# Column attention with dilated convolutions: the first attended tile is loaded inside the rows stage, and the projection stages start one slot later

## The chip, the cores and the metric

The kernel runs on one core of one Trainium2 chip. The metric is the device time of one execution in microseconds (us). The time before is 4375.47 us, the median of 3 runs (4375.22 to 4397.48).

## The reference

The input x is 8 images of 256 channels, 160 by 160 pixels, float32. Three 1x1 convolutions give q, k and v with 32 channels each; each column of an image (a fixed w) attends over its 160 rows; three dilated 3x3 convolutions of v are the values that are attended; a last 1x1 convolution from 96 to 256 channels, with the input added, gives the output. Cut to what matters:

```python
q = prelu(bn(conv1x1(feature, q_w)));  k = ...;  val = ...
qr = q.transpose(0, 3, 2, 1).reshape(B * W, H, IC)
kr = k.transpose(0, 3, 1, 2).reshape(B * W, IC, H)
att = softmax(qr @ kr, axis=-1)
for w, d in ((d1_w, 1), (d2_w, 3), (d3_w, 5)):
    t = relu(bn(dconv(val, w, d))).transpose(0, 3, 1, 2).reshape(B * W, H, IC)
    branches.append(att @ t)
res = concatenate(branches, axis=0).reshape(B, W, H, 3 * IC).transpose(0, 3, 2, 1)
out = prelu(bn(conv1x1(res, o_w)) + feature, o_alpha)
```

The branches are concatenated along the batch and then reshaped, so the 96 channels of one output image (a target) are made of attended values of several source images. They go through a buffer in HBM, `attended`. Target 3k mod 8 can be made as soon as the images that it reads are done, which is why the output work lags the attention by three images.

## The kernel before

**An image.** For each of the 8 source images PE (the matmul engine) runs a rows stage: 32 slabs of 5 rows of x (800 KB each by the profile's count) come through a ring of RING = 4 buffers, and `qkv_unit` turns two slabs into q, k and v. `load_slab(b, n)` on SP's queue waits until slab n - 4 has been used. Then comes a prologue (first scores and the first convolutions) and then NBAT = 10 slots, t = 0 to 9, each for a batch of 4 columns in each of the four groups of 40 columns. A slot holds on PE, in order: `attend(t, 0)`, `scores(t+1, 0)`, `attend(t, 1)`, `scores(t+1, 1)`, then one convolution (odd t up to 7) or two (even t up to 6); slot 8 has no convolution, slot 9 neither convolution nor scores.

**Projection stages.** During images 3 to 7 (k = 0 to 4) the output of one target per image is made too, as NST = 32 stages s, ten rows of one half of the channels each. `SLOTST[t]` says how many stages slot t holds and `FIRST[t]` is the first of them. On PE stages come after the slot's first convolution; in an even slot up to 6 the second convolution follows the first stage, in an odd slot nothing stands between the stages. Each stage is 24 matmuls as the profile counts them (L368). DVE then adds bias and x (`residual`, L607) and makes the negative part (L612), POOL adds that (`finish`, L276), SP stores the result (`store_out`, L197) and loads x for stage s + 4 into the same ring buffer (`load_x`, L192) once the store has landed. The ring is the same four buffers that the slabs of the rows stage use.

**Tiles of attended values.** A target's stages read `zc`, one buffer that holds a tile of 40 rows: stages 0 to 7, 8 to 15, 16 to 23, 24 to 31. `load_tile` (L188) is four DMAs of 600 KB on SP's queue, made of 5120 pieces of 480 bytes. The tile for stages 8 to 15 can be loaded only when stage 7 has read the old one, and in SP's program it stands right behind `store_out` of stage 7:

```python
store_out(k, s, s % RING)
if s % TST == TST - 1 and s + 1 < NST:
    sp.wait_ge(pr_done, k * NST + (s + 2))
    load_tile(k, s // TST + 1, 0)
if s + RING < NST:
    sp.wait_ge(z_out[s % RING], ...)
    load_x(k, s + RING, s % RING)
```

PE waits ahead of stages 0, 8, 16 and 24 for the tile (`zc_in[0]`). The queues of all engines are written out by hand and run in order. After image 7 a tail makes the last three targets with two tile buffers and eight x buffers; the change does not touch it.

Of the kernel before, what the change touches and what calls it, by code (L numbers as in the profile page):

```python
# [26 lines left out]
SLABS = H // R5  # L27
# [6 lines left out]
NBAT = WG // BATCH  # L34
NSB = NBAT // 2
# [5 lines left out]
NST = KT * (H // ROWS)  # L41
NTILE = H // TROWS
STAGE = ROWS * W
CH = 3 * TROWS
SLOTST = (3, 2, 3, 4, 4, 3, 3, 2, 4, 4)
LEAD = 3
TRING = 8

# [7 lines left out]
def build(nc, x, wqkv_d, wconv_d, wout_d, bn_row, bn_col, alpha, out):  # L56
# [7 lines left out]
    with ExitStack() as ctx:  # L64
# [67 lines left out]
        o_out = sem("o_out")  # L132
# [32 lines left out]
        @block.sync  # L165
        def _(sp):
            sp.dma_start(prm[:, :, 0:NPR], to_all_partitions(bn_row)).then_inc(params_in, 16)
            sp.dma_start(prm[:, :, NPR:NP], bn_col).then_inc(params_in, 16)  # L168
            sp.dma_start(alphas[:, :], to_all_partitions(alpha)).then_inc(params_in, 16)
            for n in range(3):  # L170
                sp.dma_start(wqkv[:, :, n, :], wqkv_d[n].rearrange("(t p) o -> p t o", p=128)).then_inc(weights_in, 16)
            for g in range(G):
                sp.dma_start(wconv[IC * g:IC * g + IC], wconv_d).then_inc(weights_in, 16)
                sp.dma_start(wout[IC * g:IC * g + IC], wout_d).then_inc(weights_in, 16)
            sp.wait_ge(cleared, 2)

            def load_slab(b, n):
                i = n % RING
                sp.wait_ge(slab_done, b * SLABS + (n + 1))
                sp.dma_start(ring[:, i, PAD:PAD + KT * R5 * W].rearrange("p (t n) -> p t n", t=KT),  # L180
                             x_rows[b, :, :, n * (R5 * W):(n + 1) * (R5 * W)]).then_inc(xa_in[i], 16)

            def load_tile(k, n, m):
                for g in range(G):
                    rows = bass.AP(tensor=att.tensor,
                                   offset=att.offset + target_of(k) * (3 * PIX) + (WG * g * (3 * H) + CH * n),
                                   ap=[[ND * B * PIX, IC], [3 * H, WG], [1, CH]])
                    sp.dma_start(zc_tiles[m][IC * g:IC * g + IC], rows).then_inc(zc_in[m], 16)  # L188

            def load_x(k, s, i):  # L190
                y, f = s // KT, s % KT
                sp.dma_start(z_ring[i], x_rows[target_of(k), :, f, y * STAGE:(y + 1) * STAGE]).then_inc(xr_in[i], 16)  # L192

            def store_out(k, s, i):
                y, f = s // KT, s % KT
                sp.wait_ge(z_done, k * NST + s + 3)
                sp.dma_start(out_rows[target_of(k), :, f, y * STAGE:(y + 1) * STAGE], z_ring[i]).then_inc(z_out[i], 16)  # L197

            def loads_of_rows(b):
                for n in range(SLABS):  # L200
                    load_slab(b, n)

            with sp.Fori(0, LEAD) as b:
                loads_of_rows(b)

            with sp.Fori(0, LATE) as k:
                b = k + LEAD
                for i in range(RING):
                    sp.wait_ge(z_out[i], k * (COL_USES * 16) + 16)
                loads_of_rows(b)  # L210
                sp.wait_ge(o_out, b * (NBAT * 96) + 48)
                sp.wait_ge(pr_done, k * NST + 1)
                load_tile(k, 0, 0)
                for i in range(RING):
                    sp.wait_ge(slab_done, b * SLABS + (SLABS + i + 1))
                    load_x(k, i, i)
                for t in range(NBAT):
                    for s in range(FIRST[t], FIRST[t] + SLOTST[t]):
# [5 lines that stand above are left out]
                            sp.wait_ge(z_out[s % RING], k * (COL_USES * 16) + (s // RING * 16 + 32))  # L224
                            load_x(k, s + RING, s % RING)

            sp.wait_ge(o_out, B * (NBAT * 96) + 48)
            for i in range(RING):
                sp.wait_ge(z_out[i], LATE * (COL_USES * 16) + 16)
            with sp.Fori(0, LEAD) as kt:  # L230
                k = kt + LATE
                for n in (0, 1):
                    sp.wait_ge(pr_done, k * NST + (1 if n == 0 else 1))
                    load_tile(k, n, n % 2)
                for s in range(TRING):
                    i = s % TRING
                    sp.wait_ge(z_out[i], kt * (TAIL_USES * 16) + ((LATE * COL_USES if i < RING else 0) * 16 + 16))
                    load_x(k, s, i)
                for s in range(NST):
                    if s % TST == TST - 1 and s // TST + 2 < NTILE:  # L240
                        sp.wait_ge(pr_done, k * NST + (s + 2))
                        load_tile(k, s // TST + 2, (s // TST) % 2)
                    if s + TRING < NST:
                        i = s % TRING
                        sp.wait_ge(z_out[i], kt * (TAIL_USES * 16) + ((LATE * COL_USES if i < RING else 0) * 16 + s // TRING * 16 + 32))
                        load_x(k, s + TRING, i)
            for i in range(TRING):
                sp.wait_ge(z_out[i], ((LATE * COL_USES if i < RING else 0) + LEAD * TAIL_USES) * 16 + 16)
# [52 lines left out]
        def _(pe):  # L301
# [70 lines left out]
            def image(b, k=None):  # L372
# [36 lines left out]
                for t in range(NBAT):  # L409
                    n, u, odd = t + 1, t // 2 + 1, t % 2  # L410
                    s0, ns = FIRST[t], SLOTST[t] if k is not None else 0
                    before = (t - 1) // 2 + 1


                    if t == 0:
                        conv_evicted(0, 2)
                    elif k is not None:
                        project_evicted(s0 - 2)
                    elif t == NBAT - 1:
                        attend_evicted(t - 1, 1)  # L420
                    elif odd:
                        conv_evicted(before, 0)
                    else:
                        scores_evicted(t, 1)
# [4 lines left out]
                    if n < NBAT:  # L429
                        if t == 0:  # L430
                            conv_evicted(0, 2)
                        elif k is not None:
                            project_evicted(s0 - 1)
                        else:
                            conv_evicted(before, 1 if odd else 2)
                        scores(n, 0, next_set())

                    if n < NBAT:
                        attend_evicted(t, 0)
                    elif k is not None:  # L440
                        project_evicted(s0 - 1)
                    else:
                        scores_evicted(t, 1)
# [64 lines left out]
        def _(dve):  # L508
# [105 lines left out]
            def image(b, k=None):  # L614
# [24 lines left out]
                for t in range(NBAT):  # L639
# [14 lines left out]
                            turn(b, n, 1, gp)  # L654
                    if u < NSB:
                        next_set()
                    for i in range(SLOTST[t] if k is not None else 0):
                        s = FIRST[t] + i
                        residual(k, s, s % RING, k * (COL_USES * 16) + (s // RING * 16 + 32), next_set())
                        if i == 0 and u < NSB and not odd:  # L660
                            next_set()
                    if k is None and u < NSB and not odd:
                        next_set()

            with dve.Fori(0, LEAD) as b:
# [10 lines left out]
        def _(act):  # L676
# [55 lines left out]
            def image(b, k=None):  # L732
# [13 lines left out]
                for t in range(NBAT):  # L746
                    n, u, odd = t + 1, t // 2 + 1, t % 2
                    keep_o(b, t, 0, next_set())
                    store_attended(b, t, 0)
                    if n < NBAT:  # L750
                        exponentials(b, n, 0, next_set())
                    keep_o(b, t, 1, next_set())
                    store_attended(b, t, 1)
                    if n < NBAT:
                        exponentials(b, n, 1, next_set())
                    if u < NSB:
                        keep_t(b, u, 2 if odd else 0, next_set())
                    for i in range(SLOTST[t] if k is not None else 0):
                        s = FIRST[t] + i
                        next_set()  # L760
                        if i == 0 and u < NSB and not odd:
                            keep_t(b, u, 1, next_set())
                    if k is None and u < NSB and not odd:
                        keep_t(b, u, 1, next_set())

            with act.Fori(0, LEAD) as b:
# [37 lines left out]
```

## Time and profile before

| what | value |
|---|---|
| median of 3 runs | 4375.47 us |
| profiled execution, its own time | 4376.46 us |
| its span, first to last instruction | 4374.7 us |
| mean granted TensorE clock | 0.866 |
| PE busy | 3278.8 us (75% of the span) |
| DVE busy | 2096.2 us (48%) |
| POOL busy | 1524.5 us (35%) |
| ACT busy | 1236.9 us (28%) |
| moved by DMA | 799.65 MB, 183 GB/s on average |

Busy is the union of an engine's instructions; what is missing to the span is waiting. An image without stages takes about 370 us from rows stage to rows stage, one with 32 stages about 539 us, and the tail follows. The time of a stretch is best read as the distance between the starts of PE's first `attend` of two slots.

### The profile page before, as it was taken

What the parts mean: (1) busy time and instruction counts of PE and PEld (TensorE: products, weight loads), DVE (VectorE), ACT (ScalarE), POOL (GpSimd) and SP (SyncE); (2) the same over time, 40 slices, a digit from 0 to 9 for tenths busy, and PEclk for the clock granted to TensorE, in tenths of its full rate; (3) what the DMA queues carried; (4) which work ended last, traced back from release to release, by engine and by line L of the source; (5) the groups of instructions that cost most, each with busy time, mean ns of one, the idle gap of its engine ahead of it and who ended that gap; (6) DMA issues with size and microseconds to landing.
All of it is one profiled execution on the core that took longest, in us unless ns stands there. A gap on an engine that the chain in (4) does not pass through costs nothing.

```text
span 4374.7 us, 175003 instructions
## 1 busy us (share of the span) xinstructions
PE 3278.8 (75%) x78592; PEld 2099.4 (48%) x78592; DVE 2096.2 (48%) x3114; ACT 1236.9 (28%) x3989; POOL 1524.5 (35%) x838
## 2 busy tenths in 40 slices
PE   6787887888778777877668786788758887465765
PEld 4665655665554444554345443564435644222222
DVE  5333433533445454354544445444444444476877
ACT  3443344344333222332223322332213323100000
POOL 3221222222224342243423334233342334355656
PEclk9888998998998888887888887898879888787888
DMA  8114411711645559365693656935669356699999
GB/s 288 32 40 139 144 40 44 247 40 40 225 124 162 173 167 306 104 180 155 179 302 104 180 163 186 306 103 155 176 189 294 105 161 182 187 345 329 367 320 330
DMA packets 350805, 799.65 MB, mean 183 GB/s; under 512 B 187488, under 2 KB 188000, under 8 KB 350048
## 3 DMA queue, kind: packets, MB, share of 16 engines
q1 hardware_dynamic: 297824, 631.07, 47.1%
q10 hardware_dynamic: 52224, 157.32, 10.9%
q8 instruction: 617, 10.11, 1.0%
q14 instruction: 140, 1.15, 0.1%
HBM read 499.94 MB, written 288.36 MB: 180 GB/s over the span
## 4 chain that ended last, share of the span: by engine, by line
issue 66%; POOL 33%; POOLq 0%; DVE 0%; DMA 0%; SPq 0%; ACT 0%; DVEq 0%
POOL ring L276 15%; POOL prob L271 10%; POOL k_img L262 4%; POOL k_img L276 4%; POOLq L268 0%; POOLq L275 0%; DVE q_img L517 0%; DMA alphas<-alpha 0%; POOLq L258 0%; DVE q_img L518 0%; DVE wconv_sb L544 0%; DVE wout_sb L546 0%; DVE wqkv_sb L540 0%; DVE wconv_sb L545 0%; SPq L168 0%
## 5 line engine op out<-in xcount | busy, mean ns | idle before, releaser
L344 PE MATMUL ps<-v_img,wconv_sb 32*32 32x320 f32 x34560 | 1038.6, 511 | 158.9 <-issue 146.3
L276 POOL TENSOR_TENSOR ring<-ring,rbuf 128x1600 f32<-128x1600 f32 x208 | 686.5, 3300 | 1042.9 <-DVE rbuf L612 1042.9
L368 PE MATMUL ps<-zc,wout_sb 32*128 32x400 f32 x4992 | 741.6, 744 | 281.9 <-DMA zc<-attended 227.4
L344 PEld LDWEIGHTS ps<-v_img,wconv_sb 32*32 32x32 f32 x34560 | 681.1, 112 | 483.7 <-issue 366.2
L271 POOL TENSOR_TENSOR prob<-prob,rden 128x960 f32<-128x960 f32 (+1 forms) x320 | 485.3, 1523 | 1102.0 <-DVE rden L588 1101.7
L607 DVE SCALAR_TENSOR_TENSOR ring<-ps,colbias,ring 128x400 f32<-128x400 f32 x832 | 469.0, 625 | 735.4 <-PE ps L368 602.6
L320 PE MATMUL ps<-ring,wqkv_sb 128*32 128x200 f32 (+1 forms) x12288 | 599.6, 354 | 178.4 <-DMA ring<-x 96.6
L699 ACT ACTIVATE prob<-ps,nmax 128x160 f32<-128x160 f32 x1600 | 604.6, 411 | 418.8 <-DVE nmax L581 362.5
L368 PEld LDWEIGHTS ps<-zc,wout_sb 32*128 32x128 f32 x4992 | 291.7, 216 | 702.8 <-issue 594.5
L320 PEld LDWEIGHTS ps<-ring,wqkv_sb 128*32 128x32 f32 x12288 | 422.1, 110 | 356.8 <-issue 110.5
L581 DVE TENSOR_REDUCE nmax<-ps 128x6 f32<-128x960 f32 (+1 forms) x320 | 301.9, 985 | 591.6 <-PE ps L331 591.4
L356 PE MATMUL ps<-probT,t_buf 32*96 32x160 f32 x12800 | 509.1, 307 | 71.5 <-ACT t_buf L707 34.0
L356 PEld LDWEIGHTS ps<-probT,t_buf 32*96 32x96 f32 x12800 | 467.0, 164 | 146.0 <-issue 101.5
L331 PE MATMUL ps<-k_img,q_img 32*32 32x160 f32 x12800 | 271.2, 356 | 335.0 <-ACT prob L699 276.1
L715 ACT ACTIVATE o_buf<-ps 96x1280 f32<-96x1280 f32 x160 | 199.2, 1245 | 777.8 <-PE ps L356 721.9
L707 ACT ACTIVATE t_buf<-ps,colbias 128x640 f32<-128x640 f32 x240 | 177.5, 790 | 784.2 <-PE ps L344 784.2
L688 ACT ACTIVATE probT<-ps,leakbias,alphas 128x400 f32<-128x400 f32 (+1 forms) x384 | 245.8, 709 | 538.5 <-PE ps L320 538.5
L262 POOL TENSOR_TENSOR k_img<-k_img,sign 128x200 f32<-128x200 f32 x256 | 168.2, 682 | 605.7 <-DVE k_img L562 605.7
L331 PEld LDWEIGHTS ps<-k_img,q_img 32*32 32x32 f32 x12800 | 177.1, 113 | 401.2 <-issue 376.9
L596 DVE STREAM_TRANSPOSE probT<-prob 128x480 f32<-128x480 f32 (+1 forms) x640 | 331.8, 566 | 70.6 <-POOL prob L271 70.1
L699 ACT ACTIVATION_READ_ACCUMULATOR prob<-ps,nmax 128x1 f32 x1600 | 358.1, 224 | 0.0
L612 DVE TENSOR_SCALAR rbuf<-ring,unleak 128x1600 f32<-128x1600 f32 x208 | 341.4, 1641 | 8.1
(41 smaller groups left out, 1127.1 us busy)
## 6 DMA issues: line engine op xcount, KB each, us to landing
ring<-x SPq DMA_DIRECT2D x464, 800.0 KB, 5.6
out<-ring SPq DMA_DIRECT2D x160, 800.0 KB, 6.8
attended<-o_buf ACTq DMA_DIRECT2D x480, 160.0 KB, 3.3
zc<-attended SPq DMA_DIRECT2D x104, 600.0 KB, 12.9
k_img<-x SPq DMA_DIRECT2D x48, 800.0 KB, 15.1
out<-ring ACTq DMA_DIRECT2D x48, 800.0 KB, 7.5
out<-k_img ACTq DMA_DIRECT2D x48, 800.0 KB, 7.9
q_img<-attended SPq DMA_DIRECT2D x24, 600.0 KB, 15.1
```

The costliest lines, as they stand in the source:

```text
L262: ins = pool.tensor_tensor(part, part, sign[:, 3:4].unsqueeze(2).to_broadcast([128, WG, NN]), ALU.mult)
L271: pool.tensor_tensor(p, p, scale.unsqueeze(3).to_broadcast([128, 2, z, H]), ALU.mult).then_inc(norm_done, 1)
L276: pool.tensor_tensor(z, z, rbuf[:, s % 2], ALU.add).then_inc(z_done, 1)
L320: mm = pe.matmul(ps[IC * g:IC * g + IC, at + w, sl * R5 * wide:(sl + 1) * R5 * wide], wqkv[:, t, w, :], pixels, start=(t == 0), stop=(t == ...
L331: mm = pe.matmul(ps[IC * j:IC * j + IC, at + g, H * a:H * a + H], q_img[IC * g:IC * g + IC, w, IC * q:IC * q + IC], k_img[IC * g:IC * g + ...
L344: mm = pe.matmul(ps[IC * j:IC * j + IC, at + g, 0:2 * H], wconv[IC * g:IC * g + IC, 9 * d + tap, :], v_img[IC * g:IC * g + IC, col:col + B ...
L356: mm = pe.matmul(ps[0:NB, at + j, H * gg:H * gg + H], t_buf[IC * j:IC * j + IC, buf, g, n].rearrange("p d f -> p (d f)"), probT[IC * j:IC ...
L368: mm = pe.matmul(ps[:, at + g, 0:ROWS * WG], wout[IC * g:IC * g + IC, c, 128 * f:128 * f + 128], pixels, start=(c == 0), stop=(c == 2))
L596: dve.transpose(probT[:, g, :, IC * H1 * half:IC * (H1 * half + z)].rearrange("p n (q i) -> p q n i", i=IC), probs[half][:, g, :, :].rearr ...
L607: dve.scalar_tensor_tensor(out=part, in0=ps[:, at + g, 0:ROWS * WG].rearrange("p (w h) -> p h w", h=ROWS), scalar=colbias[:, 6 + f:7 + f], ...
L612: dve.tensor_scalar(rbuf[:, s % 2], z_ring[i], 0.0, unleak[:, 3:4], ALU.min, ALU.mult).then_inc(r_ready, 1)
L699: ins = act.activation(probs[half][:, g, a, :], ps[:, at + g, H * a:H * a + H], ACT.Exp, bias=nmax[:, g, q:q + 1], accum_out=den[:, g, q:q ...
```

## The change

`SLOTST` goes from (3, 2, 3, 4, 4, 3, 3, 2, 4, 4) to (0, 3, 4, 4, 4, 4, 4, 3, 3, 3). So the first stages of the slots go from 0, 3, 5, 8, 12, 16, 19, 22, 24, 28 to none, 0, 3, 7, 11, 15, 19, 23, 26, 29. The load of a target's first tile moves from behind slab 31 to behind slab 12 (`ZC_AT`) in SP's queue. The other edits let PE, DVE and ACT keep their waits and their turns of PSUM in step in a slot without stages.

```diff
-SLOTST = (3, 2, 3, 4, 4, 3, 3, 2, 4, 4)
+SLOTST = (0, 3, 4, 4, 4, 4, 4, 3, 3, 3)
+ZC_AT = 12
...
-                loads_of_rows(b)
-                sp.wait_ge(o_out, b * (NBAT * 96) + 48)
-                sp.wait_ge(pr_done, k * NST + 1)
-                load_tile(k, 0, 0)
+                for n in range(SLABS):
+                    load_slab(b, n)
+                    if n == ZC_AT:
+                        sp.wait_ge(o_out, b * (NBAT * 96) + 48)
+                        sp.wait_ge(pr_done, k * NST + 1)
+                        load_tile(k, 0, 0)
...
+                    staged = k is not None and t > 0 and SLOTST[t - 1] > 0
...
-                    elif k is not None:
+                    elif staged:
                         project_evicted(s0 - 2)
...
-                    for i in range(SLOTST[t] if k is not None else 0):
+                    ns = SLOTST[t] if k is not None else 0
+                    for i in range(ns):
...
-                    if k is None and u < NSB and not odd:
+                    if ns == 0 and u < NSB and not odd:
                         next_set()
```

The first place is PE's queue in slot 3, an odd slot. A row is one kind of matmul with what it waits for; the rows that write `ps<-zc,wout_sb` are projection stages (12 matmuls each), `ps<-v_img,wconv_sb` is the convolution, and `zc_in0` is the semaphore of the tile. Before, the slot's stages are 8 to 11, and the wait for the tile stands ahead of the first:

```order
L331 MATMUL ps<-k_img,q_img 32x160 [waits exp_done]
L331 MATMUL ps<-k_img,q_img 32x160 x31
L386 REGISTER_ALU
L344 MATMUL ps<-v_img,wconv_sb 32x320 [waits o_kept]
L344 MATMUL ps<-v_img,wconv_sb 32x320 x143
L457 REGISTER_ALU
L380 REGISTER_ALU [waits zc_in0]
L368 MATMUL ps<-zc,wout_sb 128x400 [waits exp_done]
L368 MATMUL ps<-zc,wout_sb 128x400 x11
```

In the same slot of the changed kernel the stages are 7 to 10:

```order
L334 MATMUL ps<-k_img,q_img 32x160 [waits exp_done]
L334 MATMUL ps<-k_img,q_img 32x160 x31
L389 REGISTER_ALU
L347 MATMUL ps<-v_img,wconv_sb 32x320 [waits o_kept]
L347 MATMUL ps<-v_img,wconv_sb 32x320 x143
L383 REGISTER_ALU
L371 MATMUL ps<-zc,wout_sb 128x400 [waits exp_done]
L371 MATMUL ps<-zc,wout_sb 128x400 x11
L461 REGISTER_ALU
L386 REGISTER_ALU [waits zc_in0]
L371 MATMUL ps<-zc,wout_sb 128x400 [waits t_kept]
L371 MATMUL ps<-zc,wout_sb 128x400 x11
```

The wait for the tile now stands between two stages with no matmul of another kind between them. The same holds in slots 5 (stages 15 and 16) and 7 (stages 23 and 24).

The second place is SP's queue in the rows stage of images 3 to 7, where `ring<-x` is a slab and `zc<-attended` a quarter of a tile. Before, the tile stands behind the last slab:

```order
L180 DMA ring<-x 128x2x800
L179 REGISTER_ALU
L180 ISA
L180 DMA ring<-x 128x2x800
L211 ISA
L212 ISA
L188 ISA
L188 DMA zc<-attended 32x40x120
L188 ISA
L188 DMA zc<-attended 32x40x120
```

In the changed kernel it stands between slab 12 and slab 13:

```order
L181 DMA ring<-x 128x2x800
L214 ISA
L215 ISA
L189 ISA
L189 DMA zc<-attended 32x40x120
L189 ISA
L189 DMA zc<-attended 32x40x120
L189 ISA
L189 DMA zc<-attended 32x40x120
L189 ISA
L189 DMA zc<-attended 32x40x120
L180 REGISTER_ALU
```

Four DMAs and two waits moved ahead of 19 slab loads.

## Rows read from the trace of the kernel before

**Rows 1.** The page's costliest groups: the projection's matmuls and what they waited for

```profile
L368 PE MATMUL ps<-zc,wout_sb 32*128 32x400 f32 x4992 | 741.6, 744 | 281.9 <-DMA zc<-attended 227.4
```

**Rows 2.** Windows over image 3: prologue, then slots 0 to 9 (length first)

```profile
1209.90:1251.28 41.38, 27.51 (x1025) 18.11 (x1025) 13.61 (x23) 14.10 (x49) 8.36 (x8) 0.88 0.47 119
1251.28:1289.31 38.03, 33.48 (x968) 22.65 (x972) 14.34 (x26) 13.03 (x46) 9.69 (x5) 0.96 0.18 51
1289.31:1319.50 30.19, 24.69 (x661) 16.57 (x657) 16.11 (x27) 11.55 (x44) 12.64 (x6) 0.94 0.55 171
1319.50:1360.01 40.51, 34.56 (x973) 22.11 (x969) 18.99 (x32) 13.03 (x46) 15.65 (x7) 0.92 0.47 149
1360.01:1406.20 46.19, 35.62 (x709) 19.96 (x701) 23.30 (x37) 11.54 (x44) 18.46 (x8) 0.82 0.65 165
1406.20:1453.45 47.25, 39.27 (x992) 24.71 (x996) 23.96 (x37) 13.02 (x46) 19.81 (x9) 0.89 0.57 180
1453.45:1501.38 47.93, 33.12 (x684) 19.13 (x680) 20.27 (x32) 11.69 (x44) 16.14 (x8) 0.75 0.70 176
1501.38:1544.81 43.43, 35.57 (x976) 22.78 (x972) 19.89 (x32) 13.16 (x46) 16.09 (x8) 0.92 0.48 162
1544.81:1575.51 30.70, 24.37 (x664) 15.97 (x660) 16.15 (x27) 11.55 (x44) 12.65 (x6) 0.89 0.49 163
1575.51:1622.04 46.53, 23.36 (x421) 13.52 (x414) 23.24 (x37) 10.06 (x42) 18.47 (x8) 0.71 0.65 163
1622.04:1667.23 45.19, 19.25 (x257) 10.33 (x257) 19.37 (x26) 2.47 (x2) 20.57 (x7) 0.77 0.74 248
```

**Rows 3.** Windows over image 1, which has no stages: prologue and slot 0

```profile
476.00:512.20 36.20, 26.17 (x1031) 18.10 (x1028) 13.61 (x23) 14.10 (x49) 8.36 (x8) 0.91 0.15 51
512.20:543.30 31.10, 26.36 (x896) 20.68 (x896) 8.47 (x16) 11.55 (x44) 6.05 (x4) 0.84 0.14 36
```

**Rows 4.** Timeline of SP's queue at two tile loads inside the slots (start us, us)

```profile
1467.98 12.63 SPq L188 DMA_DIRECT2D zc<-attended  x4
...
1585.67 0.36 SPq L197 DMA_DIRECT2D out<-ring  x1
1586.22 11.74 SPq L188 DMA_DIRECT2D zc<-attended  x4
```

**Rows 5.** Timeline of PE: stages 16 and 24, and the first slabs of image 4

```profile
1490.31 5.05 PE L368 MATMUL ps<-zc,wout_sb 32*128 32x400 f32 x28 [4.12 <-DMA zc<-attended]
...
1607.41 5.01 PE L368 MATMUL ps<-zc,wout_sb 32*128 32x400 f32 x28 [17.66 <-DMA zc<-attended]
...
1667.23 10.53 PE L320 MATMUL ps<-ring,wqkv_sb 128*32 128x200 f32 x192 [23.80 <-DMA ring<-x]
```

**Rows 6.** Timeline of all engines: stage 22, first of slot 7, from PE's end to its store

```profile
1572.47 2.26 DVE L607 SCALAR_TENSOR_TENSOR ring<-ps,colbias,ring 128x400 f32<-128x400 f32 x4 [6.67 <-PE ps L368]
...
1579.51 0.35 SPq L197 DMA_DIRECT2D out<-ring  x1
```

**Rows 7.** Timelines in the rows stage of image 3: PE's slabs 8 to 11, SP's loads, the tile

```profile
1151.16 9.11 PE L320 MATMUL ps<-ring,wqkv_sb 128*32 128x200 f32 x192 [0.80 <-DVE v_img L566]
...
1153.80 46.69 SPq L180 DMA_DIRECT2D ring<-x  x20
...
1200.91 10.49 SPq L188 DMA_DIRECT2D zc<-attended  x4
```

**Rows 8.** The one x load issued at 1211.66, right behind that tile: time to landing

```profile
DMA to landing us min/median/max: 10.3/10.3/10.3
```

**Rows 9.** Timeline of SP's queue at the end of image 3: stores, then the first slabs

```profile
1630.55 0.36 SPq L197 DMA_DIRECT2D out<-ring  x1
...
1638.08 0.36 SPq L197 DMA_DIRECT2D out<-ring  x1
...
1645.77 12.22 SPq L197 DMA_DIRECT2D out<-ring  x4
1662.82 1.08 SPq L180 DMA_DIRECT2D ring<-x  x2
```

More of the change, by code:

```diff
@@ L431, in image @@
                             conv_evicted(0, 2)
-                        elif k is not None:
+                        elif staged:
                             project_evicted(s0 - 1)
@@ L439, in image @@
                         attend_evicted(t, 0)
-                    elif k is not None:
+                    elif staged:
                         project_evicted(s0 - 1)
@@ L757, in image @@
                         keep_t(b, u, 2 if odd else 0, next_set())
-                    for i in range(SLOTST[t] if k is not None else 0):
-                        s = FIRST[t] + i
+                    ns = SLOTST[t] if k is not None else 0
+                    for i in range(ns):
                         next_set()
@@ L762, in image @@
                             keep_t(b, u, 1, next_set())
-                    if k is None and u < NSB and not odd:
+                    if ns == 0 and u < NSB and not odd:
                         keep_t(b, u, 1, next_set())
```

## The prediction

> **What bounds the kernel now.** I read the costliest groups first. The projection's matmuls waited 281.9 us in all, 227.4 of it for a tile of attended values [rows 1]: the one place where PE waits long for a transfer. Then I cut image 3 at the start of each slot's first `attend` [rows 2]. PE is busy for 33.5 to 39.3 us of the even slots 0 to 6 (38.0 to 47.3 us long), but only for 23.4 of 46.5 in slot 8 and 19.3 of 45.2 in slot 9. PE's timeline says why [rows 5]: stage 24 waited 17.66 us for its tile, stage 16 waited 4.12, and the next image's first slab 23.80 for ring buffers still being stored. The rest of a slot is bound by PE's own order: a stage more costs its matmuls and a little lag.
>
> The change lives on a wait that is mostly covered today. A tile takes from SP's first issue to PE's first use 1490.31 - 1467.98 = 22.3 us and 1607.41 - 1586.22 = 21.2 us [rows 4, 5]. Stage 8 stands behind two attends, two scores and a convolution of slot 3, stage 16 behind those of slot 5, so little of that shows. SP's own part is 10.5 to 12.6 us of issuing [rows 4, 7].
>
> **The change part by part**, per target; the profile has five such images.
>
> *1. The wait between two stages.* After it, stages 8, 16 and 24 stand right behind 7, 15 and 23, with nothing between, and one tile buffer: the load cannot start earlier. Its length is a chain. Stage 22, the first of its slot as 7, 15 and 23 will be, shows PE's end to store: DVE starts at 1572.47, the store issues at 1579.51, 7.0 us [rows 6]. The tile follows the store by 0.55 (1586.22 - 1585.67) [rows 4] and takes 21.2 to 22.3. Sum 28.8 to 29.9; I take 29.4. The first matmuls after such a wait are slow: 5.01 us for 28, or 4.3 for a stage's 24, against 741.6 / 4992 x 24 = 3.57 on average [rows 1, 5], in which the slow ones are counted; I take 3.4 for a normal stage and 1.0 more for one after a wait. Each of the three costs 30.4. Behind PE's waiting instruction stand all its later attends and scores, and so DVE, ACT and POOL wait too; nothing covers it.
>
> *2. The first tile in the rows stage.* Slabs 8 to 11 take PE 9.11 us [rows 7], 2.28 each, and slab 12 begins where the next four would, 9.9 us after 1151.16 with the same 0.8 wait: 1161.07; slab 13 at 1163.3. Slab 12 was issued at 1153.80 [rows 7]. The tile behind slab 31 is the model: that slab is issued at 1153.80 + 46.69 - 0.37 = 1200.1, the tile from 1200.91 for 10.49 us, and the x load issued behind it at 1211.66 landed 10.3 later [rows 7, 8], 21.9 after the slab. Slab 13 is as large as that x load and would stand there: it lands at 1153.80 + 21.9 = 1175.7, 12.3 us late. Below, SP's issuing alone delays it: issued 11.5 after slab 12 and landing in at least the 4.4 of 1667.23 - 1662.82 [rows 5, 9], it is 6.3 late. Above, nothing of 21.9 is covered. I take 12.3, and 1.4 for the slow restart (10.53 against 9.11 for the same matmuls [rows 5, 7]): +13.7. After it the ring is full again.
>
> What orders this is the ring of descriptors. The Trainium skill (DMA: Bandwidth & Descriptors, Queues, rings and completion order) says that each DMA engine takes descriptors in ring order, so a slab issued behind a tile starts behind it. The 10.3 us of the x load against 4.4 for a slab alone agrees [rows 5, 8, 9]. By that rule the term is 12.3, without it 6.3.
>
> *3. The prologue* loses the tile's traffic. It is 41.4 us here and 36.2 in an image without stages [rows 2, 3]; the x loads stay, so I take 3.5 of the 5.2: -3.5, between 0 and -5.2.
>
> *4. The slots.* A stage more costs 3.4 us of PE. What follows a burst is slower: slot 6 has three stages as slot 2 has, and takes 43.4 against 40.5, since it follows three stages and not two [rows 2]; call it a lag of about 3.
> - Slot 0 without stages: 31.1 [rows 3] for 38.0: -7.0.
> - Slot 1, three stages after none: 30.2 + 3.4 less a lag of 1: +2.3.
> - Slot 2, four: 40.5 + 3.4 + 2.5: +5.9.
> - Slot 3, built from slot 7 (30.7 with two): + 6.8 for two stages + 3 lag + 30.4 = 70.9 for 46.2: +24.7. Slot 5 the same for 47.9: +23.0.
> - Slots 4 and 6, each 43.4 + 3.4 = 46.8, for 47.3 and 43.4: +2.9 together.
> - Slot 7, three: 30.7 + 3.4 + 3 + 30.4 = 67.5: +36.8.
> - Slot 8 loses the 17.7 wait and a stage: 46.5 - 21.1 = 25.4. Slot 9 loses a stage, and its drain is shorter: stage 31 ended on PE at 1667.23 - 23.80 = 1643.4 and its store was issued at 1657.7 (the end of the four [rows 9]), 14.3 later, because SP stores and loads in order, one stage per 7.5 us (1638.08 - 1630.55 [rows 9]). With the burst of slot 8 begun 18 us earlier relative to slot 9, I expect about 8: 45.2 - 3.4 - 6 = 35.8. Together 63 with some 2 us for a wait between stages 26 and 27 (the scores' exponentials), for 91.7: -28.7.
>
> **Sum** per target: 13.7 - 3.5 - 7.0 + 2.3 + 5.9 + 24.7 + 23.0 + 2.9 + 36.8 - 28.7 = +70.1. Five times is 350. From the profiled execution's 4376.5 that is 4727, and since the median of the runs is 1 us less, 4726. Images 0 to 2 and the tail stay.
>
> A tile is 2.4 MB, three slabs' worth, and three slabs take 7 us in the rows stage. The Trainium skill (DMA: Bandwidth & Descriptors, Specifications) puts the smallest transfer at full rate at 512 bytes, with a read-modify-write below; the pieces here are 480. The 21 us agrees [rows 4, 5]. If bytes alone counted, each of four exposures would be some 12 to 14 us less and the sum near 4470: still slower.
>
> **Rivals.**
> - *The slabs bear the tile better*: only SP's issuing counts, 6.3 for 12.3. Then 4726 - 30 = 4696. For it: the four quarters of a tile go through while slab 12 is used. Against: the x load behind the tile [rows 8].
> - *The stores and loads of x become the bound.* Five slots in a row with four stages, at 7.5 us a stage on SP [rows 9], is 30 us of a 47 us slot, and in the slots with a tile SP is held 12 us more. If each of the five had a stage waiting 4 us for x, that is +100: about 4826. For it: the end of image 3, where SP sets the pace [rows 9]. Against: the slots with a tile grow to 71 us, which gives SP room.
> - *Not slower*: the tile is there when its second stage comes, as it nearly is today. Without the three waits a target would be 3 x 30.4 - 70.1 = 21.1 us shorter, 4376 - 105 = 4271. It decides at 7.0 us per wait: below that the change wins. For it: those 21 us are real (the drain, slot 8's wait, the prologue). Against: the chain of part 1 has 7.0 us before the tile can even be issued, and 21 behind.
> - *That the tile's place in the rows stage does nothing*: slot 0 never waited for tile 0, so the move has no gain to give but the prologue's. This is inside the forecast.
>
> **Numbers.** Forecast 0.80, its own range 4680 to 4775, from lags of 0 to 5 us in slots 2, 3, 5 and 7 (plus or minus 50) and part 2's bounds (-30, +48). Smaller slab term 0.06, x as bound 0.10, not slower 0.04. The range reaches into both slower rivals: 4645 to 4810. A difference under 0.5% (22 us) can hardly be told from none. Faster 0.03, same 0.01, slower 0.96.
>
> **What would show it.** Right: PE waits 15 times about 29 us for the tile, ahead of the second stage of slots 3, 5 and 7; slot 7 is the longest grown, 31 to 67 us; the rows stage of images 3 to 7 shows one wait of 12 us at slab 13 and is 95 us long; slots 8 and 9 together take 63. Wrong: if those waits are much shorter than 28 us (part 1's chain), if the rows stage stays at 81 us (part 2), or if DVE waits for x in the middle slots.

## The result and the profile after

The changed kernel takes 4647.17 us, the median of 4 runs (4640.95 to 4655.78), against 4375.35 for the kernel before: a ratio of 1.0612, 95% interval 1.0588 to 1.0637. It is slower, as forecast, but by 272 us where 350 were forecast. That is 79 us less than the forecast time of 4726, below the forecast's own range of 4680 to 4775, and 2 us inside the low end of the wide one, 4645. The profiled execution took 4655.78 us, 279 more than the one of before.

Where the time went is plain in the page's costliest groups. This is the row that answers to [rows 1]:

```profile
L371 PE MATMUL ps<-zc,wout_sb 32*128 32x400 f32 x4992 | 749.9, 752 | 547.1 <-DMA zc<-attended 467.6
```

The projection's matmuls waited 467.6 us for tiles instead of 227.4, while PE's busy time stayed what it was, 3283.0 us for 3278.8: what was added is waiting. The rest is read by cutting image 3 of the changed kernel at the same places as in [rows 2]: rows stage, prologue, slots 0 to 9. Behind the length stand the busy times of PE, its weight loads, DVE, ACT and POOL, and at the end the granted clock, the DMA engines' busy share and GB/s.

```profile
1139.22:1236.29 97.07, 76.06 (x1536) 52.83 (x1536) 44.93 (x60) 28.77 (x45) 18.71 (x29) 0.91 0.96 287
1236.29:1272.83 36.54, 25.63 (x1026) 17.39 (x1025) 13.60 (x23) 14.08 (x49) 8.38 (x8) 0.91 0.12 45
1272.83:1303.45 30.62, 25.53 (x896) 19.87 (x896) 8.47 (x16) 11.52 (x44) 6.10 (x4) 0.89 0.15 36
1303.45:1335.08 31.63, 26.92 (x685) 16.39 (x684) 14.48 (x26) 13.00 (x46) 8.84 (x5) 1.00 0.14 34
1335.08:1381.11 46.03, 39.92 (x997) 24.20 (x992) 23.60 (x37) 13.14 (x46) 19.39 (x9) 0.93 0.48 167
1381.11:1444.50 63.39, 31.75 (x709) 18.78 (x705) 23.50 (x37) 11.66 (x44) 19.29 (x9) 0.76 0.62 159
1444.50:1493.66 49.16, 40.19 (x996) 23.92 (x992) 23.50 (x37) 13.14 (x46) 19.29 (x9) 0.90 0.47 156
1493.66:1559.62 65.96, 32.88 (x708) 19.28 (x704) 23.48 (x37) 11.66 (x44) 19.27 (x9) 0.77 0.59 153
1559.62:1605.97 46.35, 39.40 (x997) 23.90 (x992) 23.51 (x37) 13.14 (x46) 19.30 (x9) 0.93 0.48 166
1605.97:1667.88 61.91, 29.67 (x684) 19.40 (x680) 20.52 (x32) 11.52 (x44) 16.41 (x8) 0.70 0.63 163
1667.88:1694.68 26.80, 20.67 (x396) 12.49 (x392) 18.50 (x32) 10.04 (x42) 15.13 (x7) 0.84 0.50 161
1694.68:1734.10 39.42, 17.64 (x237) 10.72 (x229) 16.94 (x21) 2.47 (x2) 17.28 (x6) 0.72 0.64 225
```

The rows stage of the kernel before, which was not shown yet, is

```profile
1128.70:1209.90 81.20, 75.62 (x1536) 53.53 (x1536) 45.00 (x60) 28.81 (x45) 18.68 (x29) 0.97 0.94 303
```

Three slots grew: slot 3 from 46.2 to 63.4 us, slot 5 from 47.9 to 66.0, slot 7 from 30.7 to 61.9. PE's busy time in them did not grow with them (31.75 of 63.39). The timeline of PE in the changed kernel shows the wait in each, ahead of stages 8, 16 and 24; all fifteen such waits of the five images lie between 24.2 and 24.9 us:

```profile
1405.94 3.50 PE L371 MATMUL ps<-zc,wout_sb 32*128 32x400 f32 x24
1434.02 10.66 PE L371 MATMUL ps<-zc,wout_sb 32*128 32x400 f32 x72 [24.58 <-DMA zc<-attended]
...
1548.96 2.38 PE L371 MATMUL ps<-zc,wout_sb 32*128 32x400 f32 x12 [24.41 <-DMA zc<-attended]
...
1660.16 2.38 PE L371 MATMUL ps<-zc,wout_sb 32*128 32x400 f32 x12 [24.21 <-DMA zc<-attended]
...
1734.10 10.62 PE L323 MATMUL ps<-ring,wqkv_sb 128*32 128x200 f32 x192 [17.62 <-DMA ring<-x]
```

The last row is the next image's first slab: the drain, 23.80 us in [rows 5], is 17.62 now. In the rows stage stands the other new wait, at slabs 12 and 13:

```profile
1172.63 2.43 PE L323 MATMUL ps<-ring,wqkv_sb 128*32 128x200 f32 x48 [2.86 <-DMA ring<-x]
1188.50 8.14 PE L323 MATMUL ps<-ring,wqkv_sb 128*32 128x200 f32 x144 [13.44 <-DMA ring<-x]
```

And SP's queue at stage 7, where a tile now stands:

```profile
1403.56 0.33 SPq L193 DMA_DIRECT2D ring<-x  x1
1415.98 0.35 SPq L198 DMA_DIRECT2D out<-ring  x1
1416.53 7.86 SPq L189 DMA_DIRECT2D zc<-attended  x4
```

Stage 7 ends on PE at 1434.02 - 24.58 = 1409.44. The store follows at 1415.98 (6.5 us), the tile at 1416.53, and PE goes on at 1434.02: a tile takes 17.5 us here, not the 21.2 to 22.3 of [rows 4, 5]. The x load ahead of it was issued 12.4 us before the store; in the kernel before, the one ahead of stage 23's store stood 0.5 us ahead of it (at 1585.15 and 1585.67, in the queue of slot 7). What that is worth became the question of the experiments.

### The profile page after: what moved, and what is told of

Read it like the earlier page. It is cut to its first block, busy times and chain, and to the rows that moved or that the text cites. A ratio compares the mean times of both kernels' runs of the same rounds, so it can differ in the third digit from the quotient of the medians.

```text
span 4654.0 us, 175003 instructions
## 1 busy us (share of the span) xinstructions
PE 3283.0 (71%) x78592; PEld 2094.2 (45%) x78592; DVE 2106.3 (45%) x3114; ACT 1236.5 (27%) x3989; POOL 1524.9 (33%) x838
## 3 DMA queue, kind: packets, MB, share of 16 engines
q10 hardware_dynamic: 52224, 157.32, 10.2%
## 4 chain that ended last, share of the span: by engine, by line
issue 67%; POOL 32%; DVE 0%; POOLq 0%; DMA 0%; SPq 0%; ACT 0%; DVEq 0%
POOL ring L279 14%; POOL prob L274 10%; POOL k_img L265 4%; POOL k_img L279 4%; DVE q_img L521 0%; POOLq L271 0%; POOLq L278 0%; DMA alphas<-alpha 0%; POOLq L261 0%; DVE q_img L522 0%; DVE wconv_sb L548 0%; DVE wout_sb L550 0%; DVE wqkv_sb L544 0%; DVE wconv_sb L549 0%; SPq L169 0%
## 5 line engine op out<-in xcount | busy, mean ns | idle before, releaser
L371 PE MATMUL ps<-zc,wout_sb 32*128 32x400 f32 x4992 | 749.9, 752 | 547.1 <-DMA zc<-attended 467.6
L347 PE MATMUL ps<-v_img,wconv_sb 32*32 32x320 f32 x34560 | 1006.3, 501 | 141.1 <-issue 112.1
L323 PE MATMUL ps<-ring,wqkv_sb 128*32 128x200 f32 (+1 forms) x12288 | 616.1, 359 | 217.9 <-DMA ring<-x 135.7
## 6 DMA issues: line engine op xcount, KB each, us to landing
k_img<-x SPq DMA_DIRECT2D x48, 800.0 KB, 15.2
```

Source lines behind the costliest of these rows:

```text
L323: mm = pe.matmul(ps[IC * g:IC * g + IC, at + w, sl * R5 * wide:(sl + 1) * R5 * wide], wqkv[:, t, w, :], pixels, start=(t == 0), stop=(t == ...
L347: mm = pe.matmul(ps[IC * j:IC * j + IC, at + g, 0:2 * H], wconv[IC * g:IC * g + IC, 9 * d + tap, :], v_img[IC * g:IC * g + IC, col:col + B ...
L371: mm = pe.matmul(ps[:, at + g, 0:ROWS * WG], wout[IC * g:IC * g + IC, c, 128 * f:128 * f + 128], pixels, start=(c == 0), stop=(c == 2))
```

## The experiments

Nine kernels were run, each timed beside the kernel before on the same chip; the kernel before had medians of 4372.8, 4381.8 and 4391.2 us in the three groups, so across groups the ratio of this run to the kernel before is the better measure. The theory was: the parts add up; the loss is the exposed chain of PE's end, store, tile; the tile's length is what stands ahead of it in the rings. The rival was that slots of four stages, or PE's and ACT's work beside the transfer, set the cost.

**slots_only** undoes the second part of the change:

```diff
-ZC_AT = 12
+ZC_AT = 31
```

> The new SLOTST with the first tile loaded behind slab 31 as before. Theory: the two parts of the change add up, and the tile's place in the rows stage costs 15 us there and gives 5 back in the prologue, so 5 x 10 = 50 us less than the changed kernel: 4597 us, rows stage of images 3 to 7 back at 81 us, the waits of stages 8, 16, 24 unchanged at 24.4. Rival: the tile's place only moves waiting that slot 0 would have anyway: 4640 or more.

Measured: 4601.78 us, ratio 1.0516 (1.0469 to 1.0562). Rows stage and prologue of image 3:

```profile
1124.73:1205.20 80.47, 74.85 (x1536) 52.29 (x1536) 44.84 (x60) 28.77 (x45) 18.68 (x29) 0.98 0.94 306
1205.20:1247.89 42.69, 29.09 (x1024) 18.19 (x1025) 13.61 (x23) 14.08 (x49) 8.37 (x8) 0.84 0.45 115
```

Both are as before the change (81.2 and 41.4); the tile's place costs 42 us (by the ratios, 1.0612 - 1.0516) to 45 (by the medians) of the 272.

**tile_only** undoes the first part:

```diff
-SLOTST = (0, 3, 4, 4, 4, 4, 4, 3, 3, 3)
+SLOTST = (3, 2, 3, 4, 4, 3, 3, 2, 4, 4)
```

> The old SLOTST with the first tile loaded behind slab 12. Theory: rows stage 96 us instead of 81, prologue 5 us shorter, slots as before: 4375 + 51 = 4426 us. Rival: slot 0, which has stages here and follows the prologue, gets the rest back and the time stays within 4375 to 4395.

Measured: 4420.15 us, ratio 1.0111 (1.0062 to 1.0160), which is +47 on this group's 4372.8; the rival is out. The same two stretches:

```profile
1123.17:1221.24 98.07, 77.65 (x1536) 52.31 (x1536) 44.92 (x60) 28.81 (x45) 18.70 (x29) 0.90 0.95 284
1221.24:1258.51 37.27, 25.70 (x1025) 17.62 (x1025) 13.60 (x23) 14.10 (x49) 8.36 (x8) 0.91 0.12 45
```

The parts add up: +5.16% and +1.11% against +6.12% together.

**quarters** spreads the first tile over the rows stage:

```diff
                     if n == ZC_AT:
                         sp.wait_ge(o_out, b * (NBAT * 96) + 48)
                         sp.wait_ge(pr_done, k * NST + 1)
-                        load_tile(k, 0, 0)
+                    if n in (12, 16, 20, 24):
+                        load_tile(k, 0, 0, [(n - 12) // 4])
```

> The changed kernel with the first tile's four quarters behind slabs 12, 16, 20 and 24 instead of all behind 12. Theory one: the rows stage keeps the DMA engines about 95% busy, so each quarter's 4 to 5 us of transfer must be waited for whichever way it is cut, less 1 to 2 us of reserve each time: rows stage 91 to 95 us, 4625 to 4645 us. Rival: what costs is that one burst is longer than the ring's prefetch; quarters are hidden by it, rows stage 82 to 84 us, 4580 to 4590 us.

Measured: 4640.83 us, ratio 1.0628 (1.0583 to 1.0674), no different from the change. The rows stages of its five images take 91.8 to 97.6 us, 93.8 on average; with the burst they take 94.4 to 97.1, 95.6 on average, and before the change 80.4. The rival's 82 to 84 us is out. Cutting the burst does not hide it, each quarter makes a wait of its own on PE:

```profile
1152.73 8.57 PE L324 MATMUL ps<-ring,wqkv_sb 128*32 128x200 f32 x144 [3.23 <-DMA ring<-x]
...
1166.24 8.56 PE L324 MATMUL ps<-ring,wqkv_sb 128*32 128x200 f32 x144 [2.03 <-DMA ring<-x]
...
1178.98 4.67 PE L324 MATMUL ps<-ring,wqkv_sb 128*32 128x200 f32 x96 [1.38 <-DMA ring<-x]
...
1191.06 6.88 PE L324 MATMUL ps<-ring,wqkv_sb 128*32 128x200 f32 x144 [1.61 <-DMA ring<-x]
```

That fits the theory that the transfer itself is what is short in this stage: the DMA share was 0.94 before anything was added.

**tile_first** takes the chain and the store from ahead of the tile, in the changed kernel:

```diff
-                        store_out(k, s, s % RING)
                         if s % TST == TST - 1 and s + 1 < NST:
                             sp.wait_ge(pr_done, k * NST + (s + 2))
                             load_tile(k, s // TST + 1, 0)
+                        store_out(k, s, s % RING)
```

> The changed kernel with the tile's load moved ahead of the store of stage 7, 15, 23 in SP's queue. Theory: the wait of stage 8 is the chain PE end, 6.6 us to the store, 0.5, and then a tile that takes 17.4 with the store's 800 KB ahead of it in the ring. Without the chain and the store ahead it is 0.3 + 15 = 15.3 instead of 24.4, 15 times: 4647 - 136 = 4511 us. Rival one: the tile takes 17.4 whatever stands ahead: wait 17.7, 4547 us. Rival two: the tile takes the 21 to 22 us that it took before the change, and only the chain is saved, with the difference put down to something else: wait 21 or more, 4595 us.

Measured: 4503.38 us, ratio 1.0293 (1.0251 to 1.0336), 131 us more than this group's kernel before and so about 140 less than the change. The wait of stage 8 on PE, and its tile on SP's queue:

```profile
1401.24 2.38 PE L371 MATMUL ps<-zc,wout_sb 32*128 32x400 f32 x12 [15.44 <-DMA zc<-attended]
```

```profile
1385.99 6.30 SPq L189 DMA_DIRECT2D zc<-attended  x4
```

The wait is 15.44 and the tile 1401.24 - 1385.99 = 15.3 us: the theory's numbers, and both rivals fall. The order shows from the other side too: this store, issued behind the tile, landed 10.3 us after its issue, the one issued ahead of the tile in the changed kernel 4.2 us after.

**late_x** does the opposite and puts an x load back ahead of the store and the tile:

```diff
+                        if s % TST == TST - 1 and s + 1 < NST:
+                            r = s - 1
+                            sp.wait_ge(z_done, k * NST + s + 3)
+                            sp.wait_ge(z_out[r % RING], ...)
+                            load_x(k, r + RING, r % RING)
                         store_out(k, s, s % RING)
...
-                        if s + RING < NST:
+                        if s + RING < NST and s % TST != TST - 2:
```

> The changed kernel with one x load (for stages 10, 18, 26) held back so that SP issues it right ahead of the store of stage 7, 15 or 23 and so right ahead of the tile, as it stood before the change. Theory: the tile took 21 to 22 us before the change because an x load and a store, 800 KB each, were in the rings ahead of it, and takes 17.4 with the store alone and 15.1 with neither; so here it takes 20 or more, the waits of stages 8, 16, 24 grow from 24.4 to about 27.5, and the time by 15 x 3 = 45 to about 4690 us. Rival: the tile was slow before the change because PE's convolutions and ACT's stores of attended values ran beside it, which they do not here: tile 17.4, waits 24.4, time 4640 to 4650 us.

Measured: 4682.93 us, ratio 1.0687 (1.0651 to 1.0724). PE's wait at stage 8 and SP's queue:

```profile
1417.01 3.72 PE L376 MATMUL ps<-zc,wout_sb 32*128 32x400 f32 x20 [27.71 <-DMA zc<-attended]
```

```profile
1395.98 0.33 SPq L193 DMA_DIRECT2D ring<-x  x1
1396.42 0.37 SPq L198 DMA_DIRECT2D out<-ring  x1
1396.98 10.68 SPq L189 DMA_DIRECT2D zc<-attended  x4
```

The tile takes 1417.01 - 1396.98 = 20.0 us. One thing alone was put ahead of it, and it grew by 2.5 us, the wait by 3.1. The rival, that only the work beside the tile had made it slow, falls for this part.

**aligned** keeps slot 0 empty but puts the tile boundaries back to the starts of slots:

```diff
-SLOTST = (0, 3, 4, 4, 4, 4, 4, 3, 3, 3)
-ZC_AT = 12
+SLOTST = (0, 4, 4, 4, 4, 4, 4, 4, 2, 2)
+ZC_AT = 31
```

> SLOTST (0, 4, 4, 4, 4, 4, 4, 4, 2, 2), first tile behind slab 31: slot 0 without stages as in the change, but stages 8, 16 and 24 are again first in slots 3, 5 and 7, behind a convolution. Theory: the loss is the wait between two stages and nothing else in the shift by one slot. Slots 0 to 9 from rows: 30.6, 35, 46, 46.5, 47.3, 50.7, 46.8, 50.7, 24, 36, together 413.6 for 416.6 before, so 5 x -3: 4360 us, within 4330 to 4390. Rival: four stages in a row in every slot and the empty slot 0 cost by themselves (lags, SP's 7.5 us a stage): 4450 us or more.

Measured: 4388.66 us, ratio 1.0021 (1.0003 to 1.0039). Against slots_only, which has the same first tile and the same empty slot 0, 4.9% of the time before is gone (1.0516 - 1.0021), so the waits between stages were nearly the whole loss; the stage counts of slots 1, 7, 8 and 9 differ too, and were not taken apart. The rival, 4450 us or more for the empty slot and the rows of four stages by themselves, is out. The gain expected over the kernel before did not come. Slot 7 shows why, on PE and on SP's queue:

```profile
1600.21 2.38 PE L371 MATMUL ps<-zc,wout_sb 32*128 32x400 f32 x12 [12.42 <-DMA zc<-attended]
```

```profile
1563.77 0.35 SPq L198 DMA_DIRECT2D out<-ring  x1
1568.29 0.33 SPq L193 DMA_DIRECT2D ring<-x  x1
1568.81 0.36 SPq L198 DMA_DIRECT2D out<-ring  x1
1576.37 0.33 SPq L193 DMA_DIRECT2D ring<-x  x1
1576.89 1.18 SPq L198 DMA_DIRECT2D out<-ring  x1
1578.26 11.97 SPq L189 DMA_DIRECT2D zc<-attended  x4
```

PE had read the old tile for the last time when slot 7 began, at 1563.5, but SP worked through three stores, two landings and two x loads first: the tile went out 14.8 us later, and the convolution covers only part of that and its 22 us.

**aligned_b** is the kernel before with fewer stages at the end and ZC_AT = 31:

```diff
-SLOTST = (3, 2, 3, 4, 4, 3, 3, 2, 4, 4)
+SLOTST = (3, 2, 3, 4, 4, 4, 4, 3, 3, 2)
```

> The kernel before with SLOTST (3, 2, 3, 4, 4, 4, 4, 3, 3, 2): stages 8, 16, 24 first in slots 3, 5, 7, slots 8 and 9 emptier, slot 0 kept. Theory: slot 8 loses its 17.7 us wait, slot 9 some 6 of its drain, the stages moved cost 3.4 each where they go: slots 5, 6, 7 +3.4, +3.4, +5.5, slots 8 and 9 -19.6 and -9: -16 per target, 4373 - 80 = 4293 us. Rival: slot 7, now with a tile load in it, waits as slot 8 did and gives nothing: 4370 us.

Measured: 4367.03 us, ratio 0.9966 (0.9951 to 0.9981), far from the expected 0.982. Slots 8 and 9 of image 3 gave what was expected, 28.5 and 34.2 us for 46.5 and 45.2; slots 6 and 7 took it back, 50.8 and 47.0 for 43.4 and 30.7, with a wait of 10.8 us for the tile in slot 7. The rival, that slot 7 takes over slot 8's wait, is mostly right.

**aligned_b_first** adds the order of tile_first to it:

```diff
-                        store_out(k, s, s % RING)
                         if s % TST == TST - 1 and s + 1 < NST:
...
+                        store_out(k, s, s % RING)
```

> The same with the tile's load ahead of the store in SP's queue. Theory: the tile starts 7 us earlier after its last reader, which takes away what stage 16 and the others still wait (2 to 5 us in slots 3, 5, 7) but no more, since a convolution covers the rest: 4293 - 5 x 6 = about 4263 us. Rival: those waits are not seen any more, and the later store holds the x loads up: 4293 us or more.

Measured: 4327.56 us, ratio 0.9886 (0.9848 to 0.9925), faster than both kernels, by 1.1% than the one before. The 4263 us expected were built on aligned_b's 4293 and missed with it; against the aligned_b that was measured it is 39 us, more than the 30 expected. Slot 7 on PE:

```profile
1572.81 3.79 PE L347 MATMUL ps<-v_img,wconv_sb 32*32 32x320 f32 x85 [3.25 <-issue]
1581.76 1.72 PE L371 MATMUL ps<-zc,wout_sb 32*128 32x400 f32 x8 [5.17 <-DMA zc<-attended]
```

**aligned_b_earlier** is aligned_b with the tile one place further ahead still, behind the store of stage 6, 14 or 22:

```diff
                         store_out(k, s, s % RING)
-                        if s % TST == TST - 1 and s + 1 < NST:
-                            sp.wait_ge(pr_done, k * NST + (s + 2))
+                        if s % TST == TST - 2 and s + 2 < NST:
+                            sp.wait_ge(pr_done, k * NST + (s + 3))
                             load_tile(k, s // TST + 1, 0)
```

> SLOTST (3, 2, 3, 4, 4, 4, 4, 3, 3, 2) with the tile's load one place further ahead than in the last version: behind the store of stage 6, 14, 22 and ahead of the wait for that store's landing. Theory: in slot 7 the tile was issued 13.2 us after stage 23 although its buffer was free, because SP's queue held a store, the wait for its landing and an x load ahead of it; one place less is 6 to 7 us earlier, so the 5 to 7 us that PE still waits in slot 7 go: 4328 - 5 x 6 = about 4298 us. Rival: the x load behind the tile is then late and DVE waits for x in its place, or the time that PE lacks instructions while a tile goes through takes the gain: 4320 us or more.

Measured: 4327.33 us, ratio 0.9870 (0.9842 to 0.9897). The interval overlaps that of aligned_b_first: no gain that can be told. Slot 7 of image 3 is 42.7 us in both. The wait for the tile is gone, and the convolution has holes in its place:

```profile
1572.21 5.17 PE L347 MATMUL ps<-v_img,wconv_sb 32*32 32x320 f32 x128 [4.36 <-issue]
1579.80 3.45 PE L347 MATMUL ps<-v_img,wconv_sb 32*32 32x320 f32 x85 [2.41 <-issue]
1583.17 1.05 PE L371 MATMUL ps<-zc,wout_sb 32*128 32x400 f32 x4
```

The tile was in flight from 1558.24, so PE's holes fall where it goes through. The second half of the rival's statement fits this, and its first half does not: DVE waited 98.3 us for x in this profile and 94.2 in that of aligned_b_first. What holds PE in those holes was not tested.

## Why the prediction was wrong in size

The side held, and so did the wait between two stages; its length, and with it the sum, did not: +70.1 us per target forecast, and 594.88 - 538.53 = +56.3 in image 3 (the windows above against the sum of those of [rows 2] and the 81.20). That image grew most. From the start of image 3 to the first stage of the tail it is 2971.8 us for 2703.4, so +268 for the five, 54 each; 10.5 of the profiled execution's 279 us stand ahead of image 3, where the change does nothing.

1. **The wait between two stages** is the step that failed. Forecast 29.4 us, measured 24.58, 24.41 and 24.21: 15.0 us less per target, 75 over five. The forecast was off by 82 us against the five images (350 and 268) and by 79 against the median; the other steps' misses are of both signs and nearly cancel, which is luck. Within it the chain from PE's end to the store was about right (7.0 forecast, 6.5 measured), and the tile's duration was not (17.5 measured): I took 21.2 to 22.3 from places where the rings already held an x load and a store, and where ACT's stores of attended values followed. Where the change puts the tile, the x load has long landed. 15.3 with nothing ahead, 17.5 with the store, 20.0 with store and x load: 2.2 and 2.5 us for 800 KB each. The last 1.2 to 2.3 us up to the value of before come with work that runs beside; which work is open. The Trainium skill's rule (DMA: Bandwidth & Descriptors, Queues, rings and completion order), that an engine takes descriptors in ring order, agrees with these three numbers and with the store's 4.2 us ahead of the tile and 10.3 behind it; I had applied it to the slab and not to the tile itself. The wait's lower bound had no reason in it to be near 28.8 once the x load was gone, and the range of 4680 to 4775 held nothing for the tile's duration. The prediction set 21 us for a tile against 7 for three slabs; with nothing ahead it is 15.3 against 7, and no run changed the size of the pieces, so their part in that is not shown.
2. **The slow restart** was forecast at 1.0. Stages 8 to 10 took 10.66 us for 72 matmuls, against 10.2 at 3.4 a stage: 0.5. The first 28 of them took 4.18 us at a mean granted clock of 0.65, between its two levels; in the kernel before, 28 behind the 17.66 us wait took 4.39 at 0.50, the lower level of 1.2 GHz throughout. Why it came back sooner here is open.
3. **The tile in the rows stage**: +13.7 forecast, 97.07 - 81.20 = +15.9 measured in image 3 and 95.6 - 80.4 = +15.2 on average over the five. The wait at slab 13 is 13.44 us in image 3 and 11.7 to 12.7 in the others, for the 12.3 forecast. That slab 12, issued ahead of the tile, can be late too was missed: 2.86 us in image 3, 1.01 in image 5, and none that the profile shows in the others. The rival in which only SP's issuing counts, 6.3, fell. That the ring is full again afterwards held: PE has no other wait for a slab inside the rows stage.
4. **The prologue**: -3.5 forecast, 36.54 - 41.38 = -4.8.
5. **The slots without a tile wait.** Slot 0: -7.0 forecast, -7.4 measured. Slot 1: +2.3, +1.4. Slot 2: +5.9, +5.5. Slots 4 and 6: +2.9 together, +4.8. Slots 8 and 9: -28.7, and 66.2 for 91.7 is -25.5; the drain shortened by 6.2 as said, slot 8 was 1.4 longer than the 25.4 and slot 9 3.6 longer than the 35.8, of which I had allowed 2. These misses are of both signs and sum to +3.5 us. (The rows give -6.9 and +2.4 for slots 0 and 1 by the prediction's own working, 1 us in the whole.)
6. **Slots 3, 5, 7** together: +84.5 forecast, 191.3 - 124.8 = +66.4 measured (unrounded). Of the 18.1 between them 15.0 is step 1, 1.5 at most step 2, and what is left, 1.6, would be a lag per slot somewhat below the 3 us taken.

The rivals: x as the bound did not show. The profile has no wait of DVE for x in the five images; the kernel before has two in the last slot of each, of 2.7 to 5.0 us. "Not slower" stood on 7.0 us per wait; the best that moving the tile's load did between stages was 15.4. The break-even itself can be looked at in aligned, where the waits between stages are gone: it came out 0.2% above the kernel before and not 2.4% below, since there a slot's four stages bring SP's backlog with them (the tile 14.8 us late in slot 7). Image 3 of aligned still waits 7.79, 4.85 and 12.42 us for its tiles, 25 together, where the break-even has no wait; five times that is 125 us, and the break-even was missed by 2.6%, 114 us. My argument had no place for that, and my expectations for aligned and aligned_b failed on the same point.

## What to carry to other kernels

A buffer with one copy should be reloaded where much other work stands between its last reader and its next one; a shift of the schedule that puts both readers side by side exposes the whole reload, here 24.5 us fifteen times, more than all that was gained elsewhere. When the duration of a transfer is taken from a trace, look at what stood ahead of it in the same queue, and take it off if the change takes it away. The issue order on the DMA queue is a lever of its own: the tile ahead of the store gave 140 us in the changed kernel, and 39 us in aligned_b, where the new stage counts had given 15.

## What the runs showed of the hardware that was not expected

The rows stage, whose DMA share is 0.94, had no room even for transfers in small portions: four quarters of a tile cost 13 us of rows stage on average over the five images, one burst 15, and the two kernels' times cannot be told apart.

While a tile goes through, PE's convolution has holes of 2.4 to 4.4 us that the profile puts down to nothing but issue (the rows of slot 7 above). They stand where the gain of the earliest load should have been; that they took it is argued, not shown. Nor do they belong to the tile alone: in the changed kernel the convolutions of slots 4 and 7 of image 3 have holes of 3.10 and 3.85 us (ending at 1468.05 and 1629.18) with no tile in flight, while x loads and stores go through. Their cause stays open.
